# A graph-attention block on one Trainium2 core: mask spreads in bf16, fewer small steps per mask, maxima laid out by full products, statistics in two halves

## The chip, the cores and the metric

One core of a Trainium2 chip runs the whole block for sixteen graphs. The metric is the time of one execution on the device in microseconds (us). Before the change it was 3035.15 us, the median of three runs (3034.45 to 3036.41).

## What is computed

x holds 16 graphs (the batches) of 512 nodes with 256 features. Four graph layers follow one another, each added to x and normalised over the features:

```python
x = _layernorm(x + _L0(x))   # graph attention, 1 head of 128, output and projection side by side
x = _layernorm(x + _L1(x))   # masked multi-head attention, 8 heads of 32
x = _layernorm(x + _L2(x))   # degree * (x Wi + b) + adj (x Wj)
x = _layernorm(x + _L3(x))   # graph attention, 4 heads of 256, then one output attention, feed-forward, norm
```

The first and the fourth layer hold six graph attentions in all (idx 0; idx 1 to 4, the heads; idx 5, the output attention). Each of them computes, with two numbers f and g for every node,

```python
e = f[:, None] + g[None, :]
e = where(e > 0, e, slope * e)       # slope 0.2 in layer 0, 0.01 in layer 3
e = where(adj > 0, e, -1e9)
out = softmax(e, -1) @ values
```

## The kernel before

Nodes lie on the 128 partitions in T = 4 tiles, or features do, transposed. The program writes each engine's instructions out by itself. The work of a batch is cut into six streams (pre, mid, second, back, att, tail) of small phases, and the string TURNS gives the order in which phases of the streams follow one another; AHEAD says how many batches a stream runs ahead. So layers of three successive batches are interleaved on every engine. Each engine's queue is strictly in order, and engines wait for each other by semaphores. The eight PSUM banks are given to the products by the same order.

A graph attention (idx) goes like this. TensorE spreads g over the rows of a bank (`spread_g`, four products, one per tile, each a column of 128 nodes broadcast as weights times the identity). VectorE takes the masked maxima of the bank (`mask_rows`, `picked`, four of 512 columns), adds f (z_max), applies the slope (m_max), and subtracts: top_f = f - max. The part for e below zero is low_f = top_f + (slope - 1) f; it was split into a rounded and a remaining part (low_f_hi, low_f_lo), because the spreads run in fp32r. TensorE spreads top_f into one bank (four products) and the two parts of low_f into another (eight products, accumulated): `spread_f`. ScalarE takes exp of both banks, with g (or slope * g) as bias, for four tiles; VectorE takes the larger of the two (`larger`), GpSimd multiplies by the integer adjacency (`cut`), and TensorE multiplies by the values (`attend`: phases a0 in layer 0, a3 in layer 3). g itself was rounded for its spread by one conversion (`rounded_g`), called three times a batch: for idx 0, for the four heads together (behind fg), and for idx 5 (behind val).

Layer 1 subtracts row maxima from the scores: VectorE takes 16 maxima per group of four heads (`row_maxima`, phase mx, L1127), TensorE lays them out as rows (`max_to_rows`, mr), ScalarE copies them out. Layer norms are bn_stats of four tiles, bn_aggr, a power on GpSimd (`root`), and a scaling (`norm`).

Names used further on: h0 first projection, a0/a00/a01 first attention, x1 to x3 transposes, wh values of a head, fg the f and g of the heads, mi/mj/am the third layer, val the values of the output attention, f and e the feed-forward, w the projection of layer 1. Instructions carry the line of their helper: L585 spreads, L611 attention products, L1081 conversion of g, L1065 bn_stats, L1076 normalisation, L1115 the larger of two exponentials, L488 GpSimd's cut.

The lines of the small steps behind the maxima, the functions following:

```python
dve.tensor_tensor(top_f[:, idx, :], f_c, r["m_max"][:], ALU.subtract)                    # L1102
dve.scalar_tensor_tensor(r["low_f"][:], f_c, slope - 1, top_f[...], ALU.mult, ALU.add)   # L1104
dve.tensor_copy(low_f_hi[:, idx, :], r["low_f"][:])                                      # L1107
dve.tensor_tensor(low_f_lo[:, idx, :], r["low_f"][:], low_f_hi[...], ALU.subtract)       # L1109
```

Of the kernel before, what the change touches and what calls it, by code (L numbers as in the profile page):

```python
# [5 lines left out]
P = 128  # L6
# [72 lines left out]
def gat_mix_program(nc, x, x_t, adj, adj_t, w0, a0, wq_t, bq, wk_t, bk, wv_t, bv, wo_t, bo, w2_t, b2, wh, ah, wout,  # L79
# [13 lines left out]
    with ExitStack() as ctx:  # L93
# [46 lines left out]
        max_c = sb("max_c", [P, G1, T, HG])  # L140
        max_rows = sb("max_rows", [P, G1, N], F32R)
# [20 lines left out]
        row = {s: {n: sb(n + "_" + s, [P, T]) for n in ("g_max", "z_max", "m_max", "low_f", "rden_g", "var_eps", "rstd")}  # L162
               for s in "ab"}
# [281 lines left out]
        def _(pool):  # L445
# [10 lines left out]
            pool.memset(neg_half[:], -0.5).then_inc(ready, 1)  # L456
            pool.memset(ones[:], 1.0).then_inc(ready, 1)
# [84 lines left out]
        def _(pe):  # L542
# [52 lines left out]
            def spread_f(b, idx):  # L595
                s = stream_and_slope(idx)[0]
                for key, columns in ((("top", idx), [top_f[:, idx, :]]),
                                     (("low", idx), [low_f_hi[:, idx, :], low_f_lo[:, idx, :]])):
                    for count in highest(b, *free(b, key), sig.value("low_f_lo_" + s, idx)):
                        pe.wait_ge(*count)  # L600
# [378 lines left out]
        def _(dve):  # L979
# [18 lines left out]
            def constants_pre():  # L998
# [8 lines left out]
                dve.tensor_copy(ident_r[:], ident[:]).then_inc(constants, 1)  # L1007
                dve.tensor_scalar(edge_bias[:], adj_i, -NO_EDGE, NO_EDGE, ALU.mult, ALU.add).then_inc(constants, 1)
# [54 lines left out]
            def norm_stats(b, n, s, src):  # L1063
                for t in range(T):
                    dve.bn_stats(stats[s][:, t, :], src[:, t, :]).then_inc(sig.raised("stats_" + s, (n, t)), 1)  # L1065
                for t in range(T):
# [12 lines left out]
            def rounded_g(first, last, g):  # L1079
                s = stream_and_slope(first)[0]  # L1080
                dve.tensor_copy(g_r[:, first:last, :], g).then_inc(sig.raised("g_r_" + s, first), 1)  # L1081

            def mask_rows(b, idx):
                s, slope = stream_and_slope(idx)
                key, r, f_c = ("g", idx), row[s], f_and_g(idx)[0]
                for t in range(T):
# [16 lines left out]
                dve.wait_ge(*after(b, sig.value("top_f_" + s, idx)))  # L1103
                dve.scalar_tensor_tensor(r["low_f"][:], f_c, slope - 1, top_f[:, idx, :].bitcast(F32), ALU.mult, ALU.add)\  # L1104
                   .then_inc(sig.raised("low_f_" + s, idx), 1)
                dve.wait_ge(*after(b, sig.value("low_f_" + s, idx)))
# [260 lines left out]
```

## Time and profile before

| | |
|---|---|
| median of three runs | 3035.15 us (3034.45 to 3036.41) |
| profiled execution | 3030.52 us |
| its span, first to last instruction | 3028.7 us |
| TensorE matmuls busy | 2717.7 us (90%), 17668 |
| VectorE busy | 2071.9 us (68%), 5503 |
| ScalarE busy | 1223.2 us (40%), 2273 |
| GpSimd busy | 824.3 us (27%), 640 |
| mean granted TensorE clock | 0.941 |

The busy share is a mean over stages with different limits; a product's end is modelled, so a busy TensorE is not TensorE at its peak. The order of work in one batch repeats in the next, so most of the trace is one pattern about 181 us long.

### The profile page before, as it was taken

The page shows a single profiled execution, that of the slowest core. Times are in us where ns is not written, and L with a number is a line of the kernel's source. Part 1 is how long each engine was busy: PE and PEld are TensorE (multiplying, and loading weights), DVE is VectorE, ACT ScalarE, POOL GpSimd, SP SyncE. Part 2 cuts the span into 40 slices and gives each one's busy share as a digit, 9 for nine tenths or more (in the row PEclk, how much of TensorE's full clock was granted, in tenths as well). Part 3 has the DMA queues.
Part 4 walks back from the last instruction along what each step waited for, and adds up shares of the span by engine and source line. Part 5 has one row for each costly group of instructions (what it writes and reads, how often), then busy time and mean ns, then how long its engine had stood idle before and what let it go on. Part 6 is the DMA issues. An engine that isn't in the chain of part 4 may idle for free.

```text
span 3028.7 us, 47655 instructions
## 1 busy us (share of the span) xinstructions
PE 2717.7 (90%) x17668; PEld 2020.4 (67%) x17668; DVE 2071.9 (68%) x5503; ACT 1223.2 (40%) x2273; POOL 824.3 (27%) x640
## 2 busy tenths in 40 slices
PE   5789899898989989899898989989899998989976
PEld 3376767667676766767677676776767667676664
DVE  5675875848677585876858677584866858577463
ACT  1234353443524344353443524434353434435341
POOL 1031322213232231422313232231422323132231
PEclk7789999998999989999998999989999998999987
DMA  4000000000000000000000000000000000000000
GB/s 134 1 15 1 22 1 15 8 8 15 1 15 8 15 8 1 22 1 15 8 8 15 1 15 8 15 8 1 22 1 15 8 15 8 1 8 8 1 8 7
DMA packets 29763, 36.74 MB, mean 12 GB/s; under 512 B 2272, under 2 KB 23648, under 8 KB 29536
## 3 DMA queue, kind: packets, MB, share of 16 engines
q1 hardware_dynamic: 29536, 33.69, 3.5%
q8 instruction: 145, 2.38, 0.3%
q14 instruction: 82, 0.67, 0.1%
HBM read 25.30 MB, written 8.39 MB: 11 GB/s over the span
## 4 chain that ended last, share of the span: by engine, by line
PE 58%; DVE 23%; issue 8%; ACT 6%; POOL 4%; DMA 0%; DVEq 0%; SPq 0%; POOLq 0%; ACTq 0%
PE bank L611 13%; PE bank L570 9%; PE bank L814 7%; DVE bank L1127 5%; PE bank L697 4%; PE bank L585 4%; PE bank L703 4%; PE bank L564 4%; PE bank L687 3%; PE bank L680 3%; POOL exp_b L488 3%; DVE picked L1094 2%; PE bank L823 2%; DVE o_t L1171 2%; PE bank L741 2%
## 5 line engine op out<-in xcount | busy, mean ns | idle before, releaser
L488 POOL TENSOR_TENSOR exp_b<-exp_b,edge_t 128x512 int32<-128x512 int32 x320 | 455.1, 1437 | 1075.4 <-DVE exp_b L1115 1075.4
L611 PE MATMUL bank<-vals_b,exp_b 128*128 128x257 f32 x2560 | 659.4, 403 | 78.1 <-POOL exp_b L488 66.8
L611 PEld LDWEIGHTS bank<-vals_b,exp_b 128*128 128x128 f32 x2560 | 481.0, 197 | 233.9 <-POOL exp_b L488 117.6
L957 ACT ACTIVATE h_sb<-bank,rden_g_b 128x256 f32<-128x256 f32 x320 | 151.6, 474 | 692.7 <-DVE rden_g_b L1286 692.6
L1127 DVE CUSTOM_DVE_ANT_0 bank<-bank,edge_bias 128x512 f32<-128x512 f32 x512 | 338.9, 720 | 17.1 <-PE bank L629 16.5
L1115 DVE TENSOR_TENSOR exp_b<-exp_b,low_b 128x512 f32<-128x512 f32 x320 | 271.7, 870 | 93.1 <-ACT low_b L873 91.1
L1094 DVE CUSTOM_DVE_ANT_0 picked<-bank,edge_bias 128x512 bf16<-128x512 f32 x384 | 241.4, 683 | 108.2 <-PE bank L585 108.2
L905 ACT ACTIVATE exp_a<-bank 128x512 f32<-128x512 f32 x512 | 263.9, 608 | 96.1 <-PE bank L687 96.1
L852 ACT ACTIVATE vals_b<-bank 128x512 f32<-128x512 f32 (+1 forms) x192 | 100.9, 537 | 480.4 <-PE bank L814 280.7
L476 POOL TENSOR_TENSOR rstd_a<-var_eps_a,neg_half 128x4 f32<-128x4 f32 x48 | 51.2, 1067 | 779.4 <-DVE var_eps_a L1071 779.4
L814 PE MATMUL bank<-wo_sb,ht_all 128*128 128x259 f32 x1024 | 233.6, 383 | 0.8 <-ACT ht_all L852 0.8
L1278 DVE TENSOR_SCALAR h_sb<-h_sb 128x256 f32<-128x256 f32 x320 | 104.3, 326 | 173.2 <-ACT h_sb L957 173.2
L814 PEld LDWEIGHTS bank<-wo_sb,ht_all 128*128 128x128 f32 x1024 | 192.8, 189 | 42.9 <-issue 13.6
L869 ACT ACTIVATE exp_b<-bank,fg_b 128x512 f32<-128x512 f32 x256 | 179.3, 700 | 47.9 <-PE bank L585 46.6
L873 ACT ACTIVATE low_b<-bank,fg_b 128x512 f32<-128x512 f32 x256 | 179.3, 700 | 5.7 <-DVE exp_b L1115 5.7
L1171 DVE RECIPROCAL o_t<-bank 128x512 f32<-128x512 f32 x32 | 107.4, 3358 | 99.7 <-PE bank L703 99.7
L570 PE MATMUL bank<-wh_hi,xu_hi 128*128 128x256 f32 x512 | 164.9, 322 | 2.2 <-DVE max_c L1127 1.2
L1281 DVE SCALAR_TENSOR_TENSOR h_sb<-bank,rden_g_b,h_sb 128x256 f32<-128x256 f32 x320 | 154.8, 484 | 11.3
L570 PE MATMUL bank<-wh_lo,xu_hi 128*128 128x256 f32 x512 | 152.9, 299 | 0.0
L570 PE MATMUL bank<-wh_hi,xu_lo 128*128 128x256 f32 x512 | 152.3, 297 | 0.0
L697 PE MATMUL bank<-exp_a,vals_a 128*32 128x512 f32 x1024 | 137.2, 607 | 12.0 <-issue 9.9
L680 PE MATMUL bank<-qk 32*128 32x512 f32 x1536 | 126.9, 431 | 13.0 <-DVE max_c L1127 5.9
(185 smaller groups left out, 5408.4 us busy)
## 6 DMA issues: line engine op xcount, KB each, us to landing
x_t<-in_x_t SPq DMA_DIRECT2D x16, 512.0 KB, 3.5
xa<-in_x SPq DMA_DIRECT2D x16, 512.0 KB, 3.7
out<-h_sb SPq DMA_DIRECT2D x16, 512.0 KB, 2.9
exp_b<-in_adj SPq DMA_DIRECT2D x1, 1024.0 KB, 7.4
edge_t<-in_adj_t SPq DMA_DIRECT2D x1, 1024.0 KB, 9.6
wo_sb<-in_L_gnn_W_out SPq DMA_DIRECT2D x1, 1024.0 KB, 8.4
ht_all<-in_L_gnn_W_heads SPq DMA_DIRECT2D x2, 512.0 KB, 7.4
ht_all<-in_L_gnn_a_heads SPq DMA_DIRECT2D x4, 256.0 KB, 7.2
```

What stands on the lines that cost most here:

```text
L488: pool.tensor_tensor(high_exp(idx, j).bitcast(I32), high_exp(idx, j).bitcast(I32), edge_t[:, j, :], ALU.mult)\
L570: last = pe.matmul(dst, lhs[a](k), rhs[z](k), start=k == 0 and i == 0, stop=k == ks - 1 and i == 2)
L611: last = pe.matmul(bank(key)[:, i * width:(i + 1) * width], high_exp(idx, c)[:, t * P:(t + 1) * P], vals[:, c, 0:width], start=c == 0, sto ...
L680: pe.matmul(bank(("st", g, t, hh))[:], qk_of[g][k_part][at, t * P:(t + 1) * P], qk_of[g][q_part][at, :], start=i == 0, stop=False)
L697: last = pe.matmul(bank(("o", g))[at, :], vals_a[:, t, h * D1:(h + 1) * D1], exp1(g, t, hh), start=t == 0, stop=t == T - 1)
L814: last = pe.matmul(bank(key)[:, 0:F + 3], ht_all[:, c, t * P:(t + 1) * P], wo3_sb[:, c, :], start=c == 0, stop=c == H3 * KF - 1)
L869: act.activation(high_exp(idx, j), bank(("top", idx))[:], ACT.Exp, bias=f_and_g(idx)[1][:, j:j + 1])\
L873: act.activation(low_exp(idx, j), bank(("low", idx))[:], ACT.Exp, bias=f_and_g(idx)[2][:, j:j + 1])\
L905: act.activation(exp1(g, t, hh), bank(key)[:], ACT.Exp, scale=SCALE1).then_inc(emptied(key), 1)
L1094: dve.tensor_tensor_reduce(picked[:, t % 2, :], bank(key)[:], edge_bias[:, t, :], 1.0, START_MAX, ALU.add, ALU.max, r["g_max"][:, t:t + 1] ...
L1115: dve.tensor_tensor(high_exp(idx, j), high_exp(idx, j), low_exp(idx, j), ALU.max)\
L1127: dve.tensor_tensor_reduce(bank(key)[:], bank(key)[:], edge_bias[:, t, :], 1.0, START_MAX, ALU.add, ALU.max, max_c[:, g, t, hh:hh + 1]).th ...
```

## The change

The three columns g_r, top_f and the parts of f are bf16, and the spreads multiply by a bf16 identity. The low bank is now the sum of four spreads: top_f (already rounded, the same number as in the top bank) and three bf16 parts that add up to (slope - 1) f exactly. These parts don't depend on the maxima, so they are made in `rounded_g`, right behind g's conversion. The three instructions L1104, L1107 and L1109 are gone from `mask_rows`. The top spread waits for top_f, the low spread for top_f and the third part.

The row maxima are copied by VectorE into every 32nd column of a matrix that is zero elsewhere (max_cols), and one fp32r product of 128 columns per tile lays out the rows of four heads, in place of four fp32 products of 32 rows.

bn_stats of two tiles follow as soon as the half that holds them is written (a0, w, am, e, and the halves of y4), with a wait for that write; bn_aggr and the rest stand where they stood.

```diff
-        g_r = sb("g_r", [P, GATS, T], F32R)
-        top_f = sb("top_f", [P, GATS, T], F32R)
-        low_f_hi, low_f_lo = sb("low_f_hi", [P, GATS, T], F32R), sb("low_f_lo", [P, GATS, T], F32R)
+        g_r = sb("g_r", [P, GATS, T], BF16)
+        top_f = sb("top_f", [P, GATS, T], BF16)
+        f_below = sb("f_below", [P, GATS, T])
+        f_rest = sb("f_rest", [P, GATS, T])
+        f_parts = [sb(f"f_part{i}", [P, GATS, T], BF16) for i in range(3)]
...
+            pool.memset(max_cols[:].bitcast(F32), 0.0).then_inc(ready, 1)
...
-                        last = pe.matmul(dst[:, t * P:(t + 1) * P], c[:, t:t + 1].to_broadcast([P, P]), ident_r[:],
+                        last = pe.matmul(dst[:, t * P:(t + 1) * P], c[:, t:t + 1].to_broadcast([P, P]), ident_b[:],
...
-                                     (("low", idx), [low_f_hi[:, idx, :], low_f_lo[:, idx, :]])):
-                    for count in highest(b, *free(b, key), sig.value("low_f_lo_" + s, idx)):
+                                     (("low", idx), [top_f[:, idx, :], *[part[:, idx, :] for part in f_parts]])):
+                    for count in highest(b, *free(b, key), sig.value("top_f_" + s, idx), *([sig.value("f_part_" + s, (first,
+                                         2))] if key[0] == "low" else ())):
...
             def max_to_rows(b, g):
-                for count in highest(b, *free(b, key), *[moved(("mx", g, t, hh)) for t in range(T) for hh in range(HG)]):
+                for count in highest(b, *free(b, key), sig.value("max_cols", g)):
...
-                    for hh in range(HG):
-                        last = pe.matmul(bank(key)[hh * D1:(hh + 1) * D1, t * P:(t + 1) * P],
-                                         max_c[:, g, t, hh:hh + 1].to_broadcast([P, D1]), ident[:], start=True, stop=True)
+                    last = pe.matmul(bank(key)[:, t * P:(t + 1) * P], max_cols[:, t, :], ident_r[:], start=True, stop=True)
...
-            def norm_stats(b, n, s, src):
-                for t in range(T):
+            def tile_stats(b, n, s, src, j):
+                for t in (2 * j, 2 * j + 1):
                     dve.bn_stats(stats[s][:, t, :], src[:, t, :]).then_inc(sig.raised("stats_" + s, (n, t)), 1)
...
-            def rounded_g(first, last, g):
-                s = stream_and_slope(first)[0]
+            def rounded_g(b, first, last, f, g):
+                s, slope = stream_and_slope(first)
                 dve.tensor_copy(g_r[:, first:last, :], g).then_inc(sig.raised("g_r_" + s, first), 1)
+                below, rest = f_below[:, first:last, :], f_rest[:, first:last, :]
+                parts = [part[:, first:last, :] for part in f_parts]
+                dve.tensor_scalar(below, f, slope - 1, None, ALU.mult).then_inc(sig.raised("f_below_" + s, first), 1)
+                dve.wait_ge(*after(b, sig.value("f_below_" + s, first)))
+                dve.tensor_copy(parts[0], below).then_inc(sig.raised("f_part_" + s, (first, 0)), 1)
+                dve.wait_ge(*after(b, sig.value("f_part_" + s, (first, 0))))
+                dve.tensor_tensor(rest, below, parts[0], ALU.subtract).then_inc(sig.raised("f_rest_" + s, first), 1)
+                dve.tensor_tensor(parts[1], below, parts[0], ALU.subtract).then_inc(sig.raised("f_part_" + s, (first, 1)), 1)
+                for count in highest(b, sig.value("f_part_" + s, (first, 1)), sig.value("f_rest_" + s, first)):
+                    dve.wait_ge(*count)
+                dve.tensor_tensor(parts[2], rest, parts[1], ALU.subtract).then_inc(sig.raised("f_part_" + s, (first, 2)), 1)
...
-                dve.scalar_tensor_tensor(r["low_f"][:], f_c, slope - 1, top_f[:, idx, :].bitcast(F32), ALU.mult, ALU.add)\
-                dve.tensor_copy(low_f_hi[:, idx, :], r["low_f"][:]).then_inc(sig.raised("low_f_hi_" + s, idx), 1)
-                dve.tensor_tensor(low_f_lo[:, idx, :], r["low_f"][:], low_f_hi[:, idx, :].bitcast(F32), ALU.subtract)\
...
+                if t == T - 1 and HG - 1 in heads_of("mx", p):
+                    for count in highest(b, *[moved(("mx", g, t, hh)) for t in range(T) for hh in range(HG)],
+                                         product_of(("mr", 1 - g), 0 if g else -1)):
+                        dve.wait_ge(*count)
+                    dve.tensor_copy(max_cols[:].rearrange("p t (h c) -> p t h c", c=D1)[:, :, :, 0], max_c[:, g])\
+                       .then_inc(sig.raised("max_cols", g), 1)
...
+                    dve.wait_ge(*after(b, moved(key)))
+                    tile_stats(b, 0, "a", xa, j)
```

The order of instructions shows two places. The first is VectorE's queue from the output attention's values (val) to its mask and on; vals_b holds the values with f and g, xt_lo is the low part of the transposed x. Before:

```order
L1081 CAST g_r<-vals_b 128x4
L1058 TENSOR_TENSOR xt_lo<-bank5,xt_hi 128x512
L1058 TENSOR_TENSOR xt_lo<-bank2,xt_hi 128x512
...
L1099 SCALAR_TENSOR_TENSOR m_max_b<-z_max_b 128x4
L1102 TENSOR_TENSOR top_f<-vals_b,m_max_b 128x4
L1104 SCALAR_TENSOR_TENSOR low_f_b<-vals_b,top_f 128x4
L1107 CAST low_f_hi<-low_f_b 128x4
L1109 TENSOR_TENSOR low_f_lo<-low_f_b,low_f_hi 128x4
```

and now:

```order
L1089 CAST g_r<-vals_b 128x4
L1092 TENSOR_SCALAR f_below<-vals_b 128x4
L1094 CAST f_part0<-f_below 128x4
L1096 TENSOR_TENSOR f_rest<-f_below,f_part0 128x4
L1097 TENSOR_TENSOR f_part1<-f_below,f_part0 128x4
L1100 TENSOR_TENSOR f_part2<-f_rest,f_part1 128x4
L1064 TENSOR_TENSOR xt_lo<-bank5,xt_hi 128x512
L1064 TENSOR_TENSOR xt_lo<-bank2,xt_hi 128x512
...
L1118 SCALAR_TENSOR_TENSOR m_max_b<-z_max_b 128x4
L1121 TENSOR_TENSOR top_f<-vals_b,m_max_b 128x4
```

Five instructions now stand between g's conversion and xt_lo, and three are gone from behind top_f.

The second is VectorE's queue from the end of the first attention (xa is x, stats_a and mv_a its statistics) over the last layer's norm of an earlier batch to the first normalisation. Before:

```order
L1155 SCALAR_TENSOR_TENSOR xa<-bank2,rden_g_a,xa 128x128 x2
L1151 RECIPROCAL rden_g_a<-bank3 128x2
L1155 SCALAR_TENSOR_TENSOR xa<-bank3,rden_g_a,xa 128x128 x2
L1065 BN_STATS stats_a<-xa 128x6 x4
...
L1319 SCALAR_TENSOR_TENSOR h_sb<-h_sb,rstd_b,xbb 128x256 x4
L1260 COPY fg_b<-bank4 128x48
L1081 CAST g_r<-fg_b 128x16
L1076 TENSOR_SCALAR xa<-xa,mv_a,rstd_a 128x256 x4
```

and now:

```order
L1173 SCALAR_TENSOR_TENSOR xa<-bank2,rden_g_a,xa 128x128 x2
L1071 BN_STATS stats_a<-xa 128x6 x2
L1169 RECIPROCAL rden_g_a<-bank3 128x2
L1173 SCALAR_TENSOR_TENSOR xa<-bank3,rden_g_a,xa 128x128 x2
L1071 BN_STATS stats_a<-xa 128x6 x2
...
L1089 CAST g_r<-fg_b 128x16
L1092 TENSOR_SCALAR f_below<-fg_b 128x16
L1094 CAST f_part0<-f_below 128x16
L1096 TENSOR_TENSOR f_rest<-f_below,f_part0 128x16
L1097 TENSOR_TENSOR f_part1<-f_below,f_part0 128x16
L1100 TENSOR_TENSOR f_part2<-f_rest,f_part1 128x16
L1084 TENSOR_SCALAR xa<-xa,mv_a,rstd_a 128x256 x4
```

Half of the statistics moved in front of the second reciprocal, and the five new instructions stand in front of the first normalisation.

## Rows read from the trace of the kernel before

**Rows 1.** The page, part 4: shares of the chain that ended last, by engine.

```profile
PE 58%; DVE 23%; issue 8%; ACT 6%; POOL 4%; DMA 0%; DVEq 0%; SPq 0%; POOLq 0%; ACTq 0%
```

**Rows 2.** Timeline of VectorE, start and us: g's conversion at idx 5, three batches.

```profile
1938.29 0.17 DVE L1081 CAST g_r<-vals_b 128x4 fp32r<-128x4 f32 x1 [2.19 <-ACT vals_b L852]
...
2120.43 0.17 DVE L1081 CAST g_r<-vals_b 128x4 fp32r<-128x4 f32 x1 [2.19 <-ACT vals_b L852]
...
2300.01 0.17 DVE L1081 CAST g_r<-vals_b 128x4 fp32r<-128x4 f32 x1 [2.19 <-ACT vals_b L852]
```

**Rows 3.** Chain that ended last, within one batch: start us, us, what.

```profile
1402.08 1.54 PE bank L585 x12
...
1420.09 1.29 PE bank L585 x12
...
1456.77 1.29 PE bank L585 x12
...
1504.09 1.48 PE bank L585 x12
...
1512.09 0.23 PE bank L684 x4
1512.32 0.97 PE bank L687 x4
...
1518.65 0.39 PE bank L585 x4
...
1526.53 3.37 DVE o_t L1171
```

**Rows 4.** Windows: length; PE, PEld, DVE, ACT, POOL busy (count); clock, DMA share, GB/s.

```profile
1446.10:1452.10 6.00, 3.50 (x17) 2.73 (x15) 4.64 (x8) 1.79 (x3) 3.35 (x3) 0.72 0.00 0
1482.10:1503.50 21.40, 20.58 (x157) 14.21 (x155) 18.89 (x57) 11.70 (x23) 5.80 (x4) 1.00 0.00 1
```

**Rows 5.** Timeline of VectorE behind the maxima of idx 5.

```profile
1401.18 0.16 DVE L1102 TENSOR_TENSOR top_f<-vals_b,m_max_b 128x4 fp32r<-128x4 f32 x1
...
1401.77 0.16 DVE L1109 TENSOR_TENSOR low_f_lo<-low_f_b,low_f_hi 128x4 fp32r<-128x4 f32 x1
1401.86 0.17 DVE L1081 CAST g_r<-vals 128x4 fp32r<-128x4 f32 x1
```

**Rows 6.** Weight loads by line and form: busy us, mean ns; idle before, releasers.

```profile
L687 PEld LDWEIGHTS bank<-edge_bias_t,ident_b 128*128 128x128 bf16 x512 | 40.0, 98 | 79.2 <-issue 49.7
```

**Rows 7.** Timeline of VectorE at the output attention, and GpSimd beside it (last row).

```profile
1576.61 0.17 DVE L1081 CAST g_r<-vals_b 128x4 fp32r<-128x4 f32 x1 [2.19 <-ACT vals_b L852]
1577.26 1.29 DVE L1058 TENSOR_TENSOR xt_lo<-bank,xt_hi 128x512 fp32r<-128x512 f32 x2 [0.48 <-ACT xt_hi L857]
...
1581.02 0.72 DVE L1097 TENSOR_TENSOR z_max_b<-g_max_b,vals_b 128x4 f32<-128x4 f32 x1
...
1577.18 2.04 POOL L509 TENSOR_TENSOR exp_a<-b_bc,degree 128x512 f32<-128x512 f32 x2 [4.17 <-PE bank L564]
```

**Rows 8.** Timeline at the feed-forward's first half (e0): VectorE and GpSimd.

```profile
1431.40 0.68 DVE L1304 TENSOR_TENSOR h_sb<-bank,h_sb 128x512 f32<-128x512 f32 x1
1431.56 1.27 POOL L488 TENSOR_TENSOR exp_a<-exp_a,edge_t 128x512 int32<-128x512 int32 x1 [0.63 <-DVE exp_a L1115]
...
1432.00 1.38 DVE L1115 TENSOR_TENSOR exp_a<-exp_a 128x512 f32<-128x512 f32 x1
```

**Rows 9.** Timeline of VectorE behind the first attention's second half (a01).

```profile
1440.56 1.41 DVE L1065 BATCH_NORM_STATS2 stats_a<-xa 128x6 f32<-128x256 f32 x4
```

**Rows 10.** Timeline behind fg: VectorE (with an undisturbed norm), and GpSimd's additions (last row).

```profile
1445.81 1.24 DVE L1081 CAST g_r<-fg_b 128x16 fp32r<-128x16 f32 x1
1446.96 2.39 DVE L1076 TENSOR_SCALAR xa<-xa,mv_a,rstd_a 128x256 f32<-128x256 f32 x4
...
1458.80 1.37 DVE L1076 TENSOR_SCALAR h_sb<-h_sb,mv_b,rstd_b 128x256 f32<-128x256 f32 x4
...
1445.73 2.50 POOL L483 TENSOR_TENSOR xbb<-xb,beta_bc 128x512 f32<-128x512 f32 x2 [1.99 <-DVE h_sb L1319]
```

More of the change, by code:

```diff
@@ L140, in gat_mix_program @@
         max_c = sb("max_c", [P, G1, T, HG])
+        max_cols = sb("max_cols", [P, T, P], F32R)
         max_rows = sb("max_rows", [P, G1, N], F32R)
@@ L160, in gat_mix_program @@
         picked = sb("picked", [P, 2, N], BF16)
-        row = {s: {n: sb(n + "_" + s, [P, T]) for n in ("g_max", "z_max", "m_max", "low_f", "rden_g", "var_eps", "rstd")}
+        row = {s: {n: sb(n + "_" + s, [P, T]) for n in ("g_max", "z_max", "m_max", "rden_g", "var_eps", "rstd")}
                for s in "ab"}
         fg_b = sb("fg_b", [P, T, 3 * H3])
-        g_r = sb("g_r", [P, GATS, T], F32R)
-        top_f = sb("top_f", [P, GATS, T], F32R)
-        low_f_hi, low_f_lo = sb("low_f_hi", [P, GATS, T], F32R), sb("low_f_lo", [P, GATS, T], F32R)
+        g_r = sb("g_r", [P, GATS, T], BF16)
[3 more added lines that the diff above has]
+        f_parts = [sb(f"f_part{i}", [P, GATS, T], BF16) for i in range(3)]
         stats = {s: sb("stats_" + s, [P, T, 6]) for s in "ab"}
@@ L596, in spread_f @@
                 s = stream_and_slope(idx)[0]
+                first = min(idx, 1) if idx <= H3 else idx
                 for key, columns in ((("top", idx), [top_f[:, idx, :]]),
-                                     (("low", idx), [low_f_hi[:, idx, :], low_f_lo[:, idx, :]])):
-                    for count in highest(b, *free(b, key), sig.value("low_f_lo_" + s, idx)):
+                                     (("low", idx), [top_f[:, idx, :], *[part[:, idx, :] for part in f_parts]])):
+                    for count in highest(b, *free(b, key), sig.value("top_f_" + s, idx), *([sig.value("f_part_" + s, (first,
+                                         2))] if key[0] == "low" else ())):
                         pe.wait_ge(*count)
@@ L1133, in pre_stream @@
                     dve.wait_ge(*count)
-                rounded_g(0, 1, f_and_g(0)[1].unsqueeze(1))
+                rounded_g(b, 0, 1, *[v.unsqueeze(1) for v in f_and_g(0)[0:2]])
                 yield "g0"
@@ L1157, in mid_stream @@
                            .then_inc(emptied(key) if i else sig.raised("y0", 1 + j), 1)
+                    dve.wait_ge(*after(b, moved(key)))
+                    tile_stats(b, 0, "a", xa, j)
                 yield "stats0"
-                for count in highest(b, moved("a00"), moved("a01")):
-                    dve.wait_ge(*count)
-                norm_stats(b, 0, "a", xa)
+                norm_stats(b, 0, "a")
                 yield "norm0"
@@ L1204, in mid_stream @@
                     dve.tensor_tensor(two(xa, j), bank2(key), two(xa, j), ALU.add).then_inc(emptied(key), 1)
+                    dve.wait_ge(*after(b, moved(key)))
+                    tile_stats(b, 1, "a", xa, j)
                 yield "stats1"
-                for count in highest(b, moved("w0"), moved("w1")):
-                    dve.wait_ge(*count)
-                norm_stats(b, 1, "a", xa)
+                norm_stats(b, 1, "a")
                 yield "norm1"
@@ L1236, in mid_stream @@
                     dve.tensor_tensor(two(sums3, j), bank2(key), two(sums3, j), ALU.add).then_inc(emptied(key), 1)
+                    dve.wait_ge(*after(b, moved(key)))
+                    tile_stats(b, 2, "a", sums3, j)
                 yield "stats2"
-                for count in highest(b, moved("am0"), moved("am1")):
-                    dve.wait_ge(*count)
-                norm_stats(b, 2, "a", sums3)
+                norm_stats(b, 2, "a")
                 yield "norm2"
@@ L1297, in att_stream @@
                             dve.wait_ge(*count)
-                        rounded_g(1 + H3, 2 + H3, f_and_g(1 + H3)[1].unsqueeze(1))
+                        rounded_g(b, 1 + H3, 2 + H3, *[v.unsqueeze(1) for v in f_and_g(1 + H3)[0:2]])
                 for j in range(2):
@@ L1304, in att_stream @@
                     dve.tensor_tensor(two(h_sb, j), bank2(key), two(h_sb, j), ALU.add).then_inc(emptied(key), 1)
+                    dve.wait_ge(*after(b, moved(key)))
+                    tile_stats(b, 3, "b", h_sb, j)
             def tail_stream(b):
                 yield "stats3"
-                for count in highest(b, moved("e0"), moved("e1")):
-                    dve.wait_ge(*count)
-                norm_stats(b, 3, "b", h_sb)
+                norm_stats(b, 3, "b")
                 yield "norm3"
@@ L1321, in tail_stream @@
                 yield "stats4"
-                dve.wait_ge(*after(b, sig.value("y4", T - 1)))
-                norm_stats(b, 4, "b", h_sb)
+                for j in range(2):
+                    dve.wait_ge(*after(b, sig.value("y4", 2 * j + 1)))
+                    tile_stats(b, 4, "b", h_sb, j)
+                norm_stats(b, 4, "b")
                 yield "norm4"
```

14 lines of the change are left out of this document (5 added, 9 removed).

## The prediction

> **What bounds the kernel now.** I read the page first. The chain that ended last is more than half TensorE, a quarter VectorE, and the rest small pieces [rows 1]: no engine alone sets the time, so a saving counts only where its engine is on that chain. Then I asked how regular the run is. The same conversion in consecutive batches starts 182.14 and 179.58 us apart [rows 2], most of the others some 180.9; sixteen batches fill the run, so one batch's chain stands for all, and 0.1 us of it is worth 1.6 us. Then I walked the chain through one batch, from its 1402nd to its 1583rd microsecond, writing down each piece that the change touches [rows 3]. Four of the six spreads of twelve products (the "top" and "low" rows of a mask) lie on it, 1.29 to 1.54 us each, and one of the six spreads of four. Between 1482 and 1503.5 VectorE is busy 18.89 of 21.40 us and sets the pace with its round trips to ScalarE, though TensorE looks as busy; in the stretch from 1446 TensorE waits for VectorE, and its granted clock is 0.72, a mixture of the two levels 1.2 and 2.4 GHz [rows 4].
>
> The sum is made against the profiled execution, 3030.5 us with a span of 3028.7; the median of the runs shown, 3035.15, is 4.6 us above it, and I carry those 4.6 over. A measurement of this kernel can tell about 0.2%, 6 us, from no change.
>
> **The change, part by part, in us for one batch.**
>
> *Three small instructions go from each mask.* L1104, L1107 and L1109 stand behind each other, each waiting for the one before; from the start of top_f to the start of low_f_lo are 0.59 us, so three steps of 0.20, while an instruction without such a wait follows after 0.09 [rows 5]. TensorE now waits for top_f alone. Six masks are built in a batch; on the chain VectorE sets the pace at three of them: idx 5 (1401), head 2 (1470) and head 3 (1493). 3 x 0.59: **-1.77**. At the other three TensorE is busy with older work when the mask is ready: nothing.
>
> *The spreads.* Twelve fp32r products of 128 columns now take 1.29, 108 ns each [rows 3]; after the change they are 20 in bf16 (four for "top", sixteen for "low"), and 24 in all instead of 16. No bf16 product of 128 columns is in this trace. The nearest row is the bf16 mask product of 512 columns: four in 0.97, 242 ns each, a quarter of which is 61 ns for 128 columns. A lower bound is the pace of four products next to it, 0.23, so 57 ns; an upper bound is the bf16 weight load, 98 ns [rows 6], if it isn't hidden. I take 61, since it is the same type and width of weights: 20 x 0.061 = 1.21, so -0.08 at three places and half of it at 1504, where VectorE's row maxima come between; a spread of four goes from 0.39 to 0.24 at 1518. Together **-0.43**; with 57 ns it would be -0.69, with 98 ns +2.35. The other two spreads of twelve and the other five of four lie beside VectorE's work; if that cover went, they would give the same small sums.
>
> *The maxima.* Sixteen fp32 products (two records each) become four in fp32r: 1.01 to about 0.43, twice a batch. At the first place VectorE sets the pace [rows 4], at the second TensorE afterwards waits for VectorE's reciprocal of 3.37 [rows 3]: I count nothing, and -0.58 each if that cover went. The new copy into max_cols stands in VectorE's queue behind the last maximum of a group: one step with a wait and one without, 0.27; for group 0 it is in the stretch that VectorE bounds, **+0.27**, and the masks' maxima are queued behind it; for group 1 VectorE is idle soon after: nothing. TensorE comes to these products over a microsecond after the copy, and doesn't wait.
>
> *Five new instructions behind g_r, three times a batch.* Alone they cost steps of 0.09, 0.20, 0.20, 0.09, 0.20. But GpSimd is in the way. At the output attention (1576) g_r starts at 1576.61; the new ones follow at 1576.70, 1576.89, 1577.09, 1577.17 and 1577.37, and at 1577.18 GpSimd starts two multiplications of 1.02 and two additions [rows 7]. What happens to such a small instruction then is seen 4 us later: z_max takes 0.72 instead of 0.17, ending with GpSimd. So the fifth waits to 1578.20, and xt_lo, which waited for nothing else, starts 1.04 later; z_max then comes after GpSimd's end and no longer loses its 0.55. **+0.49**. The ends: 0, if all slip through (z_max waits for GpSimd anyway), and +1.49, if the fourth loses too and the fifth waits for GpSimd's second multiplication. TensorE's mj products wait for xt_lo, so they end with the new top_f and take back nothing more.
>
> The Trainium skill ("SBUF — State Buffer", "SBUF: two separate sides") has this as a rule: a VectorE instruction in a two-port mode or with two SBUF inputs and a GpSimd instruction exclude one another, whole instruction by whole instruction. The trace agrees (0.72 against 0.17), and by the rule all five are of the barred kinds, which speaks against this change; its price is the term above and the second rival below.
>
> *Statistics.* Two bn_stats with their wait (0.20 + 2 x 0.33 = 0.86) move in front of the last maximum of the first layer's mask, on the chain; but that maximum takes 1.38 there, half of it waiting for GpSimd's product to end [rows 8], and begins after it then: 0.86 - 0.69, **+0.17** (+0.86 if bn_stats has to wait for GpSimd as well, which no row shows). Behind a01 two of four bn_stats are done already: the four take 1.41, 0.33 apart [rows 9]: **-0.66**. At w0/w1, am0/am1 and the last layer's norm nothing on the chain waits for them: zero; VectorE has idle time there, and TensorE's products cover it.
>
> *The same five behind fg* stand right in front of the first normalisation, for which TensorE idles. There g_r takes 1.24, ending 0.07 after GpSimd's first addition, and the normalisation's first tile waits for the second, to 1448.23 [rows 10]. Now f_below takes that place, to 1448.30; part0, rest, part1, part2 and the tile follow at 0.03, 0.20, 0.09, 0.20, 0.09, and the tile itself needs 0.41 (four take 1.37 undisturbed, 0.32 apart): it ends at 1449.32 instead of 1448.39. **+0.93** (0.73 if f_below slips between the two additions). So the gain at a01 is more than given back here. The third group, behind top_f of idx 5, delays the low parts of mj by 0.3, with 1.5 us of idle VectorE behind them: nothing.
>
> At the start a memset on GpSimd and the early identity lie in the 14 us in which all wait for loads; 0.2 at most, not counted. SP's queue has nothing moved.
>
> Sum: -1.77 - 0.43 + 0.27 + 0.49 + 0.17 - 0.66 + 0.93 = -1.00; times 16 is -16; 3030.5 - 16 + 4.6 = **3019**. With the better ends (no collision at 1577, 57 ns) it is 3007.
>
> **The rivals.**
>
> *Loads that don't hide (slower).* If a bf16 pair of load and product costs its load's 98 ns, the spreads add 2.35 instead of saving 0.43, the batch changes by +1.78: 3063. The sum changes sign at 74 ns a pair. For it: no short bf16 pair is in the trace, and the load's record is 98 ns. Against: pairs go at 57 ns right beside it [rows 3], and the 512-column products leave no room for an unhidden load of that length. The Trainium skill ("TensorE: Matmul & The Clock Gate", "Back-to-back issue gap") gives about 81 ns for a sustained pair at 128 columns; no run here shows it. By that figure the spreads would add 1.09 and the time would be some 3043. Loads that hide by half, 80 ns a pair, would add 1.03 and give 3043. Chance of this case, whole or half, 0.17.
>
> *A second collision.* The fourth of the five starts at 1577.17, GpSimd at 1577.18: if it loses, one more microsecond goes in each batch, and the sum is 0: 3035, no change. Nothing in the trace says who wins. 0.20.
>
> *The clock moves.* The same code ran a batch in 179.58 and in 182.14 [rows 2], 1.3 to either side of the rest, with the granted clock falling where TensorE had waited [rows 4]. The change moves those waits by up to a microsecond. If all batches went like the short one, -1.3 x 16 more: 2998 (0.12); like the long one: 3040 (0.05).
>
> *It doesn't shorten the masks' path.* If at heads 2 and 3 VectorE then waits for products instead, 1.18 of the 1.77 is lost, the batch changes by +0.18: 3038. For it: TensorE is as busy as VectorE there. Against: VectorE has no gap of its own but those for ScalarE. 0.06.
>
> **How the numbers follow.** The forecast has 0.40, with its own range 3007 to 3030. Faster by over 0.2% (under 3029): the forecast, the better clock and a few hundredths of the collision, 0.57. Within: most of the collision and half of the lost path, 0.20. Slower: loads, worse clock, the rest, 0.23. Low 2998 takes in the better clock; high 3044 takes in the collision, the worse clock and the loads that hide by half; beyond it lie the loads at 98 ns.
>
> **What would show it.** Right: the twenty spread products in about 1.2 us at full clock; top_f to the first product 0.14; the three small instructions gone from the chain at heads 2 and 3; f_part2 at the output attention some 0.8 us long with GpSimd busy; from a01's reciprocal to the first transposition about 0.3 us more than now; batches of about 179.9 us. Wrong: spread products 75 ns or more apart, two long instructions among the five, or batches still 180.9 apart with all terms as forecast, which would mean that the clock took it.

## The result, and the profile after

3017.95 us is the median of five executions of the changed kernel (3014.02 to 3024.49), beside 3034.45 for the kernel before on the same chip: ratio 0.995, 95% interval 0.9940 to 0.9961, so 16.5 us less. 3019 was forecast. The profiled execution is the slowest of the five: 3024.49, with a span of 3022.6 against 3028.7 before. The trace can therefore show 6 of the 16 us; the executions that gained more left none.

The page of the changed kernel, part 4, answers to [rows 1]: TensorE gave two points of the chain to VectorE.

```profile
PE 56%; DVE 25%; issue 8%; ACT 6%; POOL 5%; DMA 0%; DVEq 0%; another core or an unknown queue 0%; SPq 0%; POOLq 0%; ACTq 0%
```

The conversions of g at the output attention, timeline of VectorE (start, us), as in [rows 2]:

```profile
1209.10 0.17 DVE L1089 CAST g_r<-vals_b 128x4 bf16<-128x4 f32 x1 [2.92 <-ACT vals_b L858]
...
1389.69 0.17 DVE L1089 CAST g_r<-vals_b 128x4 bf16<-128x4 f32 x1 [2.91 <-ACT vals_b L858]
...
1570.67 0.17 DVE L1089 CAST g_r<-vals_b 128x4 bf16<-128x4 f32 x1 [2.92 <-ACT vals_b L858]
```

180.59 and 180.98 apart. Over fourteen batches the mean is 180.64, before 180.77. The forecast wanted 179.9: in the traced execution the steady part gained 0.13 a batch, not 1.00, and 4.1 of the 6 us come from the time ahead of the first such conversion (312.06 to 307.94). So the median came out as forecast, while the traced batches bear out little of the working. Where each term went is seen in one batch. The chain, start and us, answers to [rows 3]:

```profile
1395.78 1.22 PE bank L591 x20
...
1415.15 1.13 PE bank L591 x20
...
1451.13 1.13 PE bank L591 x20
...
1478.41 0.18 DVE max_cols L1145
...
1498.42 1.22 PE bank L591 x20
```

The twenty spread products take 1.22 or 1.13 where 1.21 was forecast. New on the chain is the copy into max_cols. VectorE at the output attention, its counterpart of [rows 7]:

```profile
1390.25 0.15 DVE L1097 TENSOR_TENSOR f_part<-f_below,f_part 128x4 bf16<-128x4 f32 x1
1390.44 0.89 DVE L1100 TENSOR_TENSOR f_part<-f_rest,f_part 128x4 bf16<-128x4 f32 x1
1391.25 1.28 DVE L1064 TENSOR_TENSOR xt_lo<-bank,xt_hi 128x512 fp32r<-128x512 f32 x2
...
1395.00 0.17 DVE L1116 TENSOR_TENSOR z_max_b<-g_max_b,vals_b 128x4 f32<-128x4 f32 x1
```

Only the fifth of the five lost to GpSimd, and z_max no longer does, both as forecast. Behind fg, to be held against [rows 10]:

```profile
1438.87 1.23 DVE L1089 CAST g_r<-fg_b 128x16 bf16<-128x16 f32 x1
1440.01 0.16 DVE L1092 TENSOR_SCALAR f_below<-fg_b 128x16 f32<-128x16 f32 x1
1440.21 1.12 DVE L1094 CAST f_part<-f_below 128x16 bf16<-128x16 f32 x1
...
1442.02 0.18 DVE L1100 TENSOR_TENSOR f_part<-f_rest,f_part 128x16 bf16<-128x16 f32 x1 [0.40 <-DVE f_part L1097]
1442.12 1.38 DVE L1084 TENSOR_SCALAR xa<-xa,mv_a,rstd_a 128x256 f32<-128x256 f32 x4
```

f_below slipped between GpSimd's two additions, the other case that the prediction named, and part0 waits for the second.

### The profile page after: what moved, and what is told of

It reads as the page before. It is cut to its first block, busy times and chain, and to the rows that moved or that the text cites. A ratio compares the mean times of both kernels' runs of the same rounds, so it can differ in the third digit from the quotient of the medians.

```text
span 3022.6 us, 47320 instructions
## 1 busy us (share of the span) xinstructions
PE 2654.9 (88%) x17446; PEld 1957.3 (65%) x17540; DVE 2060.8 (68%) x5487; ACT 1224.7 (41%) x2273; POOL 824.6 (27%) x641
## 4 chain that ended last, share of the span: by engine, by line
PE 56%; DVE 25%; issue 8%; ACT 6%; POOL 5%; DMA 0%; DVEq 0%; another core or an unknown queue 0%; SPq 0%; POOLq 0%; ACTq 0%
PE bank L619 13%; PE bank L576 8%; PE bank L820 7%; DVE bank L1138 5%; PE bank L703 4%; POOL exp_b L494 4%; PE bank L709 4%; PE bank L686 3%; PE bank L693 3%; PE bank L570 3%; PE bank L591 3%; DVE exp_b L1126 3%; PE bank L829 2%; PE bank L747 2%; DVE o_t L1189 2%
## 5 line engine op out<-in xcount | busy, mean ns | idle before, releaser
L619 PE MATMUL bank<-vals_b,exp_b 128*128 128x257 f32 x2560 | 683.5, 414 | 89.9 <-POOL exp_b L494 79.3
L619 PEld LDWEIGHTS bank<-vals_b,exp_b 128*128 128x128 f32 x2560 | 496.9, 204 | 253.8 <-POOL exp_b L494 129.5
L1126 DVE TENSOR_TENSOR exp_b<-exp_b,low_b 128x512 f32<-128x512 f32 x320 | 259.0, 832 | 74.9 <-ACT low_b L879 74.5
L1304 DVE RECIPROCAL rden_g_b<-bank 128x1 f32<-128x1 f32 x320 | 52.6, 164 | 142.1 <-PE bank L619 141.9
```

What stands on the lines that cost most here:

```text
L619: last = pe.matmul(bank(key)[:, i * width:(i + 1) * width], high_exp(idx, c)[:, t * P:(t + 1) * P], vals[:, c, 0:width], start=c == 0, sto ...
L1126: dve.tensor_tensor(high_exp(idx, j), high_exp(idx, j), low_exp(idx, j), ALU.max)\
```

## The experiments

All twelve kernels were timed beside the kernel before, in four sets (its median is 3033 to 3034 in each; the table has that of e1 to e4). The traces, one execution of each kernel, are compared by five stretches of a batch, from starts in the timelines (mean of fourteen batches, us): A, g's conversion at vals_b to top_f of idx 5; B, on to a01's reciprocal; C, on to the first transposition of xa; D, on to the first reciprocal of o_t; the fifth, on to the next conversion, is 50.04 to 50.06 in every kernel. The half clock is 2 x (1 - granted clock) x length, summed over thirty windows of a batch: the time at 1.2 GHz.

| kernel | median | batch | A | B | C | D | at half clock |
|---|---|---|---|---|---|---|---|
| before | 3033.8 | 180.77 | 5.36 | 38.27 | 8.90 | 78.20 | 15.9 |
| changed | 3018.0 | 180.64 | 5.71 | 37.92 | 8.91 | 78.05 | 16.6 |
| e1 spreads | 3035.1 | 181.22 | 5.71 | 37.38 | 9.63 | 78.44 | 17.8 |
| e2 maxima | 3045.7 | 181.58 | 5.36 | 37.75 | 8.89 | 79.55 | 16.3 |
| e3 statistics | 3031.5 | 180.78 | 5.36 | 38.60 | 8.17 | 78.60 | 13.2 |
| e4 five later | 2996.8 | 179.24 | 5.71 | 37.17 | 8.15 | 78.15 | 14.9 |
| e5 no maxima | 3016.3 | 180.77 | 5.71 | 38.97 | 8.91 | 77.11 | 20.0 |
| e6 no statistics | 3025.5 | 180.66 | 5.71 | 37.23 | 9.60 | 78.06 | 16.3 |
| e7 one wait | 3012.3 | 180.05 | 5.71 | 38.02 | 8.91 | 77.37 | 16.6 |
| e8 additions later | 2976.5 | 177.36 | 5.71 | 37.43 | 6.98 | 77.19 | 11.5 |
| e9 spreads, copy | 3030.4 | 181.05 | 5.71 | 37.55 | 9.60 | 78.13 | 17.1 |
| e10 before, additions later | 2989.0 | 177.63 | 5.36 | 37.69 | 6.82 | 77.69 | 9.5 |
| e11 idle products | 2984.9 | 177.88 | 5.71 | 36.87 | 8.91 | 76.35 | 8.3 |
| e12 all | 2957.9 | 176.39 | 5.71 | 37.79 | 6.61 | 76.23 | 10.0 |

**One part at a time.** e1 is the changed kernel without max_cols and without statistics in halves; e2 and e3 are the kernel before with one of these:

```diff
 e2:
-    for count in highest(b, *free(b, key), *[moved(("mx", g, t, hh)) ...]):
+    for count in highest(b, *free(b, key), sig.value("max_cols", g)):
 e3, at a0, w, am, e:
+    dve.wait_ge(*after(b, moved(key)))
+    tile_stats(b, 0, "a", xa, j)
```

> The kernel before with the bf16 spreads alone: three steps gone from each mask, five instructions behind each conversion of g; maxima and statistics as before. Sum theory, by the prediction's terms: -1.77 - 0.43 + 0.49 + 0.93 = -0.78 a batch, 3034.5 - 12.5 = 3022, and every piece of the trace shorter or longer as in the changed kernel. Rival (head 3's 0.59 is lost, because GpSimd's cut and TensorE end later there; five behind fg cost 1.09 as the changed kernel's trace has it): -1.18 - 0.43 + 0.49 + 1.09 = -0.03, 3034, no change. Clock rival: anything between, with pieces of unchanged code longer or shorter where the granted clock differs.

> The kernel before with the maxima laid out by four products and the copy into max_cols alone. Sum theory by the prediction: +0.27 a batch, 3034.5 + 4 = 3038.8. Rival (the copy waits on the semaphores of all the maxima's banks one after the other and costs 0.65, as between the last maximum and the copy's end in the changed kernel's trace): +0.65 a batch, 3045. Both: the 16 fp32 products' 0.58 stays hidden; if it doesn't, 3034.5 - 5 = 3030.

> The kernel before with the statistics in two halves alone. Sum theory: +0.17 - 0.66 = -0.49 a batch, 3034.5 - 7.8 = 3026.7. Rival (the first half's statistics sit in front of exp_a's last maximum and of the reciprocal at full price, 0.86 - 0.66 = +0.20): 3037.7. In the trace: a01's reciprocal to the first normalisation shorter by 0.66.

e1: 3035.06, ratio 0.9999 (0.9988 to 1.0010). e2: 3045.72, 1.0040 (1.0028 to 1.0052). e3: 3031.46, 0.9991 (0.9983 to 1.0000). Alone the parts give +1, +12 and -2 against 3033.8: +11, while all three give -16. e2 came out at its rival's 3045; e3 is 5 above its sum. The parts don't add up in time, but they do in C, whose end waits for VectorE and which is 8.88 to 8.91 in all fourteen batches of before: there e1 is +0.73 and e3 -0.73, and the changed kernel +0.01. e1's total fits the rival, but not by the rival's working, which had +1.09 behind fg. Its batches, windows (length; PE, PEld, DVE, ACT, POOL; clock, DMA share, GB/s):

```profile
493.22:671.49 178.27, 162.58 (x1154) 119.58 (x1153) 126.28 (x335) 76.42 (x142) 51.31 (x39) 0.97 0.03 10
...
855.11:1033.39 178.28, 162.59 (x1154) 119.58 (x1153) 126.32 (x335) 76.42 (x142) 51.30 (x39) 0.97 0.03 10
1033.39:1217.36 183.97, 168.91 (x1154) 124.90 (x1153) 126.50 (x336) 76.53 (x142) 51.38 (x39) 0.94 0.03 10
```

The same instructions take 178.28 or 183.97 us, with 10.2 and 23.9 us at half clock: 5.69 / 13.7 = 0.42 us for each us of it. Over the 140 batches of before, changed and e1 to e8, each kernel about its own mean, the slope is 0.34.

**The five behind fg, later.**

```diff
-    rounded_g(b, 1, 1 + H3, *f_g)
+    rounded_g(b, 1, 1 + H3, *f_g, now=False)
+    yield "wh", 0, 1                    # after the first normalisation
+    f_in_parts(b, 1, 1 + H3, f_g[0])
```

> The changed kernel, but the five instructions behind fg's conversion of g stand behind the four tiles of the first normalisation, where VectorE idles for 1.20 before xt_lo. Sum theory: the five cost 0.93 where they stood (by the changed kernel's trace 1.09), so 3018 - 15 (to -17) = 3001 to 3003, with a01's reciprocal to the first transposition about 8.2 instead of 9.23. Rival (the normalisation then loses as much to GpSimd's second addition, as g_r did): no change, 3018. Clock rival: a gain of half or twice this, with the granted clock of the stretches of half clock different.

2996.83, ratio 0.9876 (0.9862 to 0.9890): 21 us under the changed kernel. C lost 0.76 a batch, or 12 us; the rest is shared with the clock (B -0.75, half clock -1.7). VectorE in e4:

```profile
1430.13 1.23 DVE L1089 CAST g_r<-fg_b 128x16 bf16<-128x16 f32 x1
1431.28 2.39 DVE L1084 TENSOR_SCALAR xa<-xa,mv_a,rstd_a 128x256 f32<-128x256 f32 x4
1433.59 0.16 DVE L1097 TENSOR_SCALAR f_below<-fg_b 128x16 f32<-128x16 f32 x1
```

The normalisation is back at 2.39, as in [rows 10], and the five fit into VectorE's idle time: their price was theirs and GpSimd's together.

**One part taken out.** e5 and e6 are the changed kernel with the maxima, or the statistics, as before.

> The changed kernel with the maxima as before (sixteen fp32 products, no copy): spreads and statistics together. If the parts add up, the maxima's price of 11.9 alone (3045.7 against 3033.8) comes back: 3018 - 12 = 3006. If the parts work only together, the sum of the spreads' 0 and the statistics' -2.4: 3031, slower than the changed kernel.

> The changed kernel with the statistics in one place, as before: spreads and maxima together. By the prediction's terms the statistics gave -0.49 a batch, so 3018 + 8 = 3026. By the sum of the parts measured alone (0 and +11.9): 3045.

e6: 3025.47, ratio 0.9977 (0.9968 to 0.9986): +7.5, the forecast's +8, and C is +0.69. e5: 3016.32, ratio 0.9945 (0.9933 to 0.9957), within the changed kernel's spread and neither of the two times expected, while D falls by 0.94. Its batches are the riddle: ten of the fourteen are 180.80 to 180.94 long, as are most of before's (180.76 to 181.09). One batch's stretch around its half clock in before, e5 and e2, 80 us each, in three fences (columns as above):

```profile
1240.00:1320.00 80.00, 71.12 (x415) 56.21 (x418) 70.24 (x196) 32.10 (x58) 28.97 (x22) 0.89 0.02 8
```

```profile
1220.00:1300.00 80.00, 69.55 (x406) 56.47 (x405) 67.24 (x186) 29.53 (x53) 29.09 (x23) 0.87 0.04 14
```

```profile
1447.00:1527.00 80.00, 71.53 (x451) 52.90 (x450) 66.62 (x199) 35.17 (x64) 26.06 (x19) 0.91 0.02 8
```

17.1, 20.5 and 13.7 us at half clock in batches of 181.09, 180.93 and 180.93. The kernel with less work on its path runs longer at half clock, and the batch stays as long. What e5 saved in D, B gave back: 38.97, though the code of B is the changed kernel's. In the seven kernels with that code in B (changed, e4, e5, e7, e8, e11, e12) it goes from 36.87 with 8.3 us at half clock to 38.97 with 20.0. Counted within B alone it is sharper: in the 36 of their batches without half clock there, B is 36.34 to 36.43, and in the 30 with the most of it, 6.8 us, 39.19 to 39.27. So the parts can be compared in B's batches at full clock. B of such a batch in before, e3, e1 and the changed kernel, and of a batch of the changed kernel with 6.8 us at half clock, in five fences (columns as above):

```profile
317.41:354.48 37.07, 31.44 (x193) 26.12 (x194) 30.69 (x77) 15.26 (x27) 15.74 (x12) 1.00 0.04 15
```

```profile
858.03:895.44 37.41, 31.71 (x195) 26.37 (x196) 30.97 (x79) 15.25 (x27) 15.99 (x12) 1.00 0.05 15
```

```profile
498.93:534.99 36.06, 31.20 (x213) 25.65 (x212) 30.55 (x77) 15.39 (x27) 15.75 (x12) 1.00 0.05 15
```

```profile
1036.24:1072.62 36.38, 31.43 (x215) 25.88 (x214) 30.67 (x79) 15.39 (x27) 15.99 (x12) 1.00 0.05 16
```

```profile
2480.73:2519.93 39.20, 34.26 (x211) 28.18 (x209) 31.09 (x78) 15.39 (x27) 15.98 (x12) 0.91 0.06 14
```

At full clock the spreads take about 1.0 off B and the statistics add 0.3, alone or together.

**One wait for the copy.**

```diff
-    for count in highest(b, *[moved(("mx", g, t, hh)) ... for hh in range(HG)],
-                         product_of(("mr", 1 - g), 0 if g else -1)):
+    for count in highest(b, moved(("mx", g, T - 1, HG - 1)), product_of(("mr", 1 - g), 0 if g else -1)):
```

> The changed kernel, the copy into max_cols waiting for the last maximum alone (VectorE works in order) and for the product that last read the matrix. If the several waits are what makes 0.65 of the forecast 0.27: -0.38 a batch, 3018 - 6 = 3012, and the last maximum to the copy's start shorter by 0.4. Rival (the time lies in something else): 3018.

3012.32, ratio 0.9934 (0.9922 to 0.9947): 5.6 under the changed kernel, as expected. The last maximum of group 0, the copy and VectorE's next instruction in the changed kernel, then in e7, then without a copy in e5:

```profile
1477.21 0.73 DVE L1138 CUSTOM_DVE_ANT_0 bank<-bank,edge_bias 128x512 f32<-128x512 f32 x1
...
1478.41 0.18 DVE L1145 CAST max_cols<-max_c 128x16 fp32r<-128x16 f32 x1 [0.41 <-DVE max_c L1138]
1478.50 1.29 DVE L1126 TENSOR_TENSOR exp_b<-exp_b,low_b 128x512 f32<-128x512 f32 x2
```

```profile
1476.37 0.73 DVE L1138 CUSTOM_DVE_ANT_0 bank<-bank,edge_bias 128x512 f32<-128x512 f32 x1
...
1477.19 0.18 DVE L1144 CAST max_cols<-max_c 128x16 fp32r<-128x16 f32 x1
1477.28 1.29 DVE L1126 TENSOR_TENSOR exp_b<-exp_b,low_b 128x512 f32<-128x512 f32 x2
```

```profile
1478.94 0.73 DVE L1138 CUSTOM_DVE_ANT_0 bank<-bank,edge_bias 128x512 f32<-128x512 f32 x1
...
1479.59 1.28 DVE L1126 TENSOR_TENSOR exp_b<-exp_b,low_b 128x512 f32<-128x512 f32 x2
```

From the last maximum to the copy it is 1.20 against 0.82, to the next instruction 1.29, 0.91 and 0.65. So this copy costs VectorE 0.64 with all waits and 0.26 with one; 0.27 was forecast. The copy of group 1, for which nothing was forecast, meets GpSimd. The copy and GpSimd's products in the changed kernel, then in e7:

```profile
1504.58 0.80 DVE L1145 CAST max_cols<-max_c 128x16 fp32r<-128x16 f32 x1 [0.33 <-DVE max_c L1138]
...
1502.40 2.93 POOL L494 TENSOR_TENSOR exp_b<-exp_b,edge_t 128x512 int32<-128x512 int32 x2 [16.72 <-DVE exp_b L1126]
```

```profile
1503.06 1.09 DVE L1144 CAST max_cols<-max_c 128x16 fp32r<-128x16 f32 x1
...
1501.19 2.92 POOL L494 TENSOR_TENSOR exp_b<-exp_b,edge_t 128x512 int32<-128x512 int32 x2 [16.72 <-DVE exp_b L1126]
```

It ends with GpSimd's two products whether it starts early or late, and VectorE's next instruction comes 1.83 and 1.82 after the last maximum, against 0.87 in e5. So one wait saves 0.38 once a batch, 6 in the kernel, beside 5.6 measured. How much of group 1's delay reaches the end isn't shown: D has 0.94 for both copies (78.05 - 77.11), but D moves with the clock too. With the copies it grows by 1.35 from before to e2 and shrinks by 0.38 from e1 to e6.

**GpSimd's additions, later.** e8 is the changed kernel, e10 the kernel before, both with:

```diff
-    for count in earlier(b, sig.value("y4", T - 1, -1)):
+    for count in highest(b, sig.value("y4", T - 1, -1),
+                         *([sig.value("norm_a", (0, T - 1), 1)] if b + 1 < B else [])):
         pool.wait_ge(*count)
     add_row(b, "beta", xbb, xb, 3)
```

> The changed kernel, GpSimd's two additions of beta waiting for the first normalisation's four tiles instead of running beside g's conversion and the five. If the collision is the price there: the conversion of g 0.17 instead of 1.23, part0 0.17 instead of 1.12, the normalisation some 2.3 earlier after a01's reciprocal, so up to -2.3 a batch: 3018 - 37 = 2981. If the additions only collide elsewhere (behind the normalisation they meet xt_lo and the next additions, of bo): a gain of under half of that, 3000 to 3018.

> The kernel before, with GpSimd's additions of beta behind the first normalisation. If the collision costs as the trace of before has it (g's conversion 1.24 instead of 0.17, the normalisation 2.39 instead of 1.37): -2.1 a batch, 3033.5 - 33 = 3000; then the change is worth 24 in a kernel without that collision (2976.5), against 16 with it, and the five behind fg cost more through GpSimd than by themselves. If the five are the main victims: 3033.5 - 17 = 3016 or slower.

e8: 2976.47, ratio 0.9811 (0.9798 to 0.9825), 41 under the changed kernel. e10: 2988.96, 0.9849 (0.9835 to 0.9862), 45 under before. VectorE behind fg in e8, then in e10:

```profile
1418.52 0.17 DVE L1089 CAST g_r<-fg_b 128x16 bf16<-128x16 f32 x1
1418.61 0.17 DVE L1092 TENSOR_SCALAR f_below<-fg_b 128x16 f32<-128x16 f32 x1
...
1419.66 0.17 DVE L1100 TENSOR_TENSOR f_part<-f_rest,f_part 128x16 bf16<-128x16 f32 x1 [0.38 <-DVE f_part L1097]
1419.75 1.38 DVE L1084 TENSOR_SCALAR xa<-xa,mv_a,rstd_a 128x256 f32<-128x256 f32 x4
```

```profile
1427.73 0.17 DVE L1081 CAST g_r<-fg_b 128x16 fp32r<-128x16 f32 x1
1427.82 1.37 DVE L1076 TENSOR_SCALAR xa<-xa,mv_a,rstd_a 128x256 f32<-128x256 f32 x4
```

1.23 became 0.17, part0's stall is gone, C is 1.93 shorter in e8 and 2.08 in e10. The Trainium skill's rule of mutual exclusion ("SBUF — State Buffer", "SBUF: two separate sides") agrees: the same casts take 1.23 and 1.24 beside a GpSimd addition and 0.17 without. That collision cost before and changed kernel alike; without it the change is worth 12.5 us (2988.96 - 2976.47, in two sets), not 24 as expected: the five weren't its main victims. Both kernels gained more than C gives (2.08 x 16 = 33 of e10's 45): half clock fell to 9.5.

**The clock, moved on purpose.** e9 only adds work to e1, the copy with its waits, which nothing reads. e11 gives TensorE products to do while it waits; their results are overwritten.

```diff
 e11, before the wait of the first transposition (x1), and the same with 2 before q0's:
+    for count in highest(b, *free(b, key)): pe.wait_ge(*count)
+    for i in range(6):
+        pe.matmul(bank(key)[:], ident_b[:], edge_bias[:, i % T, :], start=True, stop=True)
```

> The spreads alone, and the copy into max_cols behind the last maximum with its waits, which nobody reads: the sixteen fp32 products stay as before. This only adds work on VectorE to a kernel that takes 3035. Sum theory: the copy costs what it cost alone, +11.9, or the forecast +4: 3039 to 3047. Clock theory (the spreads alone lost their gain to a longer time at half clock, and any shift of the waits lets it show, as spreads with the maxima at 3025 suggests): not slower than 3035 though work was added, about 3020 to 3033, with less than the 17.8 us at half clock in a batch. Rival (the four products in place of sixteen are what made spreads with maxima faster): 3045.

> The changed kernel with idle work for TensorE where it waits behind fg: six bf16 products of 512 columns into the bank of the first transposition before its wait, and two into q0's bank before its wait (they are overwritten; about 0.24 each at full clock, 0.43 at half, in idle stretches of 2.80 and 1.08). Sum theory: no change, 3018, or up to +0.5 a batch, 3026, where they end late. Clock theory: the granted clock stays full in more of the stretch behind, the half-clock time in a batch falls from 16.6, and a batch shortens by 0.35 for each us of it: with 7 us less, 3018 - 37 = 2981.

e9: 3030.43, ratio 0.9983 (0.9972 to 0.9994); executions from 3016.7 to 3036.3, as wide as e1's (3018.9 to 3038.3). Work was added, and it is no slower than before and, by the table, 0.17 a batch under e1. That speaks for the clock, weakly. e11 speaks clearly: 2984.91, ratio 0.9837 (0.9824 to 0.9851), 33 us faster than the changed kernel with more work in it; 2981 was expected. TensorE in e11 (one of the six products left no record in any batch):

```profile
1424.49 1.24 PE L569 MATMUL bank<-edge_bias,ident_b 128*128 128x512 bf16 x5
1426.67 1.64 PE L575 MATMUL bank<-ident,xa 128*128 128x128 f32 x8 [0.94 <-DVE xa L1094]
...
1428.37 0.59 PE L635 MATMUL bank<-edge_bias,ident_b 128*128 128x512 bf16 x2
```

C is unchanged at 8.91, so the added products delay nothing there; B and D are 2.75 shorter, at 8.3 us of half clock a batch instead of 16.6. In B it can be followed: ten of e11's fourteen batches have no half clock there, at 36.36 to 36.43, where the changed kernel has three, at 36.35 to 36.38.

**All together.** e12 is the changed kernel with e4 and e7, GpSimd's additions waiting for the third part behind fg, and three idle products before q0:

```diff
 e12, the additions of beta:
+    for count in highest(b, sig.value("y4", T - 1, -1), sig.value("f_part_b", (1, 2))):
 before q0's wait:
+    for i in range(3):
+        pe.matmul(bank(key)[:], ident_b[:], edge_bias[:, i, :], start=True, stop=True)
```

> The changed kernel with what the runs before point to together: the five behind fg after the first normalisation, GpSimd's additions of beta after the five, the copy into max_cols with one wait on the maxima, and three idle products of 512 columns in front of q0's wait. Sum theory, from the kernel with late additions alone (2976.5): one wait -6, the five taken off the path -0.69 a batch (the idle time left before the first transposition there) or -11: 2959.5, the idle products nothing. Clock theory: as that, and by the idle products 2 to 3 us less at half clock in a batch at 0.35 each, -14 more: about 2945. If the additions, now later, collide with the attention of head 0: 2970 to 2980.

2957.88, ratio 0.9755 (0.9736 to 0.9774): 2.5% under the kernel before and 60 us under the changed one. It is what the sum said, 2959.5, not 2945; half clock went down by 1.5 a batch from e8, not by 2 to 3. The sum's hit isn't a proof of its terms: C gave 0.37 of the 0.69 expected there.

## Why the prediction was right, and where not

**Spreads.** Right: 61 ns a product, 1.22 for twenty, and 57 ns, 1.13, at two of the four places. The rival of loads that don't hide is refuted. The Trainium skill ("TensorE: Matmul & The Clock Gate", "Back-to-back issue gap") gives about 81 ns for such a sustained pair; the trace disagrees, with 61 and 57. The prediction's lower bound of 57 ns had no ground, though: it was read off products of another shape, 32 rows and 512 columns, so that 57 came true is luck:

```profile
1511.91 0.41 PE L684 MATMUL bank<-max_rows,first_row_r 32*128 32x512 f32 x4
```

**Three small instructions gone.** Right in kind. In B, where one mask and two spreads were to give 0.59 + 0.16 = 0.75, they and the spreads gave about 1.0 at full clock. In D, where two of the three masks and the smaller spreads were to give 1.18 + 0.27 = 1.45, e5, which has them without the copy, is 1.09 shorter than before; e1 has them too and is 0.24 longer. There the clock takes it: in the batches with 6.6 to 6.8 us at half clock in D, e1 is 76.82 to 76.86 and before 77.93 to 78.01, and in those with 13 us e1 is 78.91 to 80.17. In the changed kernel D is only 0.15 shorter.

**The copy** is the term that was mis-sized: "+0.27" for group 0 and "nothing" for group 1. In VectorE's queue group 0's copy costs 0.64, and 0.26 with one wait on the maxima: the rest was waiting on the semaphores of all the maxima's banks, where the last one's would do since VectorE works in order. The mechanism was right (a step with a wait), the number of waits wasn't counted. For group 1 GpSimd was left out: the copy waits for its products to end.

**Five at the output attention.** +0.49 forecast, A says +0.35; the second collision, a rival at 0.20, didn't come.

**Five behind fg, statistics behind a01.** +0.93 was forecast, or 0.73 if f_below slips, which it did: +0.73 (e1's C). Statistics -0.66: -0.73 (e3's C). Together +0.01 where +0.27 was forecast.

**Statistics at e0.** +0.17 was forecast. In B's batches at full clock it is +0.3: 37.07 to 37.12 in before and e2, 37.37 to 37.41 in e3; 36.06 to 36.17 in e1 and e6, 36.35 to 36.38 in the changed kernel.

**Sum.** The forecast's terms by stretch are A +0.49, B -0.58, C +0.27, D -1.18, together -1.00 a batch. Measured in the traces: A +0.35, B -0.35 (-0.7 at full clock), C +0.01, D -0.15, together -0.14. So 3019 is right for the median, and the trace of the slowest execution bears out only part of its working: A, B at full clock and C were better than forecast, D far worse. Errors both ways make the hit in part luck. The clock was a rival with a chance of 0.17; the runs make it more than that: it decides how much of a local gain reaches the end in this kernel (e5: 0.94 saved in D, 1.05 lost in B). Why the other executions of the changed kernel were 5 to 10 us faster than the traced one, and what makes so many batches 180.9 us long, stays open; that they have to do with where the half clock falls is likely from e1, e5 and e11, and not shown.

## What to carry to other kernels

Ask of each small instruction put in front of a path what GpSimd does at that microsecond, and move GpSimd's work if it can wait: in this kernel delaying two additions of beta gave 41 to 45 us, more than the whole change. Count the semaphores an instruction waits for; where an engine works in order the last of its own is enough (5.6 us here). And before adding local gains up, compare a stretch only between batches with the same time at half clock in it: a gain next to TensorE's stalls can be taken back (e5), and idle products in a stall can be worth more than an optimisation (e11).

## What the runs showed of the hardware

TensorE's clock fell after a stretch in which the trace, where a product's end is modelled, has it busy all the time. In the changed kernel, windows of 2 us each (columns as above):

```profile
1433.00:1435.00 2.00, 2.00 (x20) 2.00 (x20) 1.93 (x8) 0.00 (x0) 0.00 (x0) 1.00 0.00 0
1435.00:1437.00 2.00, 2.00 (x17) 2.00 (x17) 1.97 (x10) 0.00 (x0) 1.17 (x1) 0.88 0.00 0
1437.00:1439.00 2.00, 2.00 (x11) 2.00 (x11) 1.97 (x7) 0.61 (x1) 0.21 (x1) 0.50 0.00 0
```

What TensorE did before the fall were fg's 24 products of 12 columns each, until 1435.4, and then nine of 256 columns. And nearly equal batches of 180.9 to 181.1 us at 20.5, 17.1 or 13.7 us of half clock, in three kernels, I had not expected at all.
